# One score tile for the selected tokens, another order of TensorE's work in causal attention, and the modulation products in two groups

## The edit

The scores of the selected tokens now lie in one tile of 128 partitions x 512: heads 0 to 7 on partitions 0 to 63, heads 8 to 15 on 64 to 127. There is one scale, one maximum, one subtraction and one exponential in place of two; four transposes in place of eight; ScalarE and VectorE each copy out half of them; and the value products and the output projection are split by the same two groups. In causal attention the score tile `scores(n, 0)` is issued between the two halves of the value products instead of after them. The last four modulation products of layer 0 stay where the ten were, with a load of their own, and the six of layer 1 go behind the linear attention. The numbers of products of zeros change at several places.

```diff
@@ WARM @@
-    ... "a0 0": 8,  "a0 2": 8, "ln1.2 mean 0": 16, ... "f3 7 0": 10,
+    ... "a0 0": 12,  "a0 2": 8, "ln1.2 mean 0": 4, ... "f3 7 0": 14,
+    "a0 1": 4, "att8 3 scores 1": 4, "f3 8": 2,
-        FILLS = {(8, 25): 4, (8, 33): 4}
+        FILLS = {(8, 25): 4, (8, 33): 4, (8, 7, 0): 2, (8, 7, 1): 2, (8, 8, 0): 3, (8, 8, 1): 2}
@@ a0_pe @@
-            loaded(pe, "wmod_in")
-            mod_pe(pe, [0, 1], 2)
+            loaded(pe, "gates0_in")
+            mod_pe(pe, [0], 2)
@@ first_pe @@
             a0_pe(pe)
+            loaded(pe, "wmod_in")
+            pe.wait_ge(sem("mods_made"), 1)
+            mod_pe(pe, [1])
             ln_pe(pe, 1, 2, X, "ln_x1", 1)
@@ att_pe @@
+            def first_scores(n):
+                ...
+                scores(n, 0)
                     for half in range(2):
+                        if causal and half == 1 and n < steps:
+                            first_scores(n)
                         c = value_at(width, p, half, j)
                         i = nc.tensor.matmul(ps[PV_BANK][64 * half:64 * half + 64, o:T], values[:, c:c + 64], exps[:, ring(v).start + half, o:T],
                 if n < steps:
-                    ...
-                    scores(n, 0)
+                    if not causal or v is None:
+                        first_scores(n)
@@ f3_pe @@
             for g in range(2):
                 pe.wait_ge(sem("f3_qk"), at("f3_qk", g + 1))
-                nc.tensor.matmul(ps[SCORES[g]][:], q4[:, 0:128], key_heads[:, g], start=True, stop=True).then_inc(sem("f3_s"), 1)
+                i = nc.tensor.matmul(ps[4][64 * g:64 * g + 64, :], q4[:, 0:64], key_heads[:, g], start=True, stop=True, tile_position=(0, 64 * g))
+            i.then_inc(sem("f3_s"), 1)
...
-            for n in range(8):
-                if n % 4 == 0:
-                    warm(f"f3 7 {n // 4}")
-                    pe.wait_ge(sem("f3_p"), at("f3_p", n // 4 + 1))
+            warm("f3 7 0")
+            pe.wait_ge(sem("f3_p"), at("f3_p"))
+            for n in range(4):
...
+                for g in range(2):
+                    i = nc.tensor.matmul(ps[7][64 * g:64 * g + 64, 16 * n:16 * n + 16], pT[:, n // 2, 128 * (n % 2) + 64 * g:128 * (n % 2) + 64 * g + 64],
+                                         value_pairs[:, 4 * g + n].rearrange("p e d -> p (e d)"), start=True, stop=True, tile_position=(0, 64 * g))
...
-            nc.tensor.matmul(ps[5][:, 0:128], narrow[:, 0:128], wo4[:], start=True, stop=True).then_inc(sem("f3_wo"), 1)
+            for g in range(2):
+                i = nc.tensor.matmul(ps[5][S, 0:128], narrow[0:64, 64 * g:64 * g + 64], wo4[:, g, :], start=(g == 0), stop=(g == 1))
+            i.then_inc(sem("f3_wo"), 1)
@@ f3_act @@
-            for g in range(2):
-                act.wait_ge(sem("f3_smx"), at("f3_smx", g + 1))
-                nc.scalar.activation(s4[:, 512 * g:512 * g + 512], s4[:, 512 * g:512 * g + 512], ACT.Exp).then_inc(sem("f3_p"), 1)
+            act.wait_ge(sem("f3_smx"), at("f3_smx"))
+            nc.scalar.activation(s4, s4, ACT.Exp).then_inc(sem("f3_p"), 1)
+            act.wait_ge(sem("f3_pt"), at("f3_pt", 1))
+            nc.scalar.activation(pT[:, 0, 0:256], ps[5][:, 0:256], ACT.Copy).then_inc(sem("f3_ptcA"), 1)
@@ f3_dve @@
-            for g in range(2):
-                us = slice(8 * g, 8 * g + 8)
-                dve.wait_ge(sem("f3_s"), at("f3_s", g + 1))
-                ...
+            dve.wait_ge(sem("f3_s"), at("f3_s"))
+            nc.vector.scalar_tensor_tensor(out=s4v, in0=ps[4][:].rearrange("p (u n) -> p u n", n=64), scalar=RS8,
+            ...
+            dve.wait_ge(sem("f3_pt"), at("f3_pt", 2))
+            nc.vector.tensor_copy(pT[:, 1, 0:256], ps[3][:, 0:256]).then_inc(sem("f3_ptcD"), 1)
```

More of the change, by code:

```diff
@@ L315, in build @@
         wqkv4 = sb("wqkv4", [128, 384])
-        wo4 = sb("wo4", [128, 128])
+        wo4 = sb("wo4", [64, 2, 128])
         w14 = sb("w14", [128, 512])
@@ L659, in f0_dve @@
                                     k("half").rearrange("p (o c) -> p o c", o=1).broadcast_to([128, NG // 2, 32]), ALU.mult).then_inc(sem("f0_blocks"), 1)
-            mod_dve(dve, [1, 2, 3], 4, 2)
+            mod_dve(dve, [1, 2, 3], 5, 2)
             for half in range(2):
@@ L1396, in scores @@
                                  start=True, stop=True, tile_position=(r.start, 0)).then_inc(sem("att_s"), 1)
+            def first_scores(n):
+                p = n // 4
+                if n % 4 == 0:
+                    warm(f"att{width} {n} stacks")
+                    if p < 2:
+                        pe.wait_ge(sem("att_stD"), a + units_of(width))
+                        pe.wait_ge(sem("att_stA"), 3 * a + (units_of(width) if p == 0 else 2 * BUILT[width] - units_of(width)))
+                    pairs_loaded(pe, width, p)
+                scores(n, 0)
             for n in range(steps + LAG + PV_LAG + 1):
@@ L1873, in build @@
         xs, x1, x2n, proc = selm[R, 0:128], selm[R, 128:256], selm[R, 256:384], selm[R, 384:512]
-        msel, osel = u[7][R, 0:64], u[7][R, 128:256]
+        msel, osel, by_group = u[7][R, 0:64], u[7][R, 128:256], u[7][:, 256:320]
         narrow = u[8]
@@ L1877, in build @@
         cs, wsel, ssq = small2[R, 172:180], small2[R, 180:181], small2[R, 181:184]
-        smx, ssum, srec = small2[R, 184:200], small2[R, 200:216], small2[R, 216:232]
-        s4 = wide2[R, 8:10].rearrange("p a b -> p (a b)")
+        smx, ssum, srec = small2[:, 184:192], small2[:, 200:208], small2[:, 216:224]
+        s4 = wide2[:, 8]
         q4, pT = wide2[:, 10], wide2[:, 4:6]
@@ L1884, in hot_i @@
             return hot[:, 128 * i:128 * i + 128]
-        SCORES = (4, 3)
+        S = slice(0, KS)
         key_heads = wide2[:, 0:2]
@@ L1958, in f3_pe @@
             i.then_inc(sem("f3_cnt"), 1)
-            for n in range(8):
-                if n % 4 == 0:
-                    warm(f"f3 7 {n // 4}")
-                    pe.wait_ge(sem("f3_p"), at("f3_p", n // 4 + 1))
-                i = nc.tensor.transpose(ps[(5, 4)[n // 4]][:, 128 * (n % 4):128 * (n % 4) + 128], s4[:, 128 * n:128 * n + 128], ident)
-                if n % 4 == 3:
+            warm("f3 7 0")
+            pe.wait_ge(sem("f3_p"), at("f3_p"))
+            for n in range(4):
+                i = nc.tensor.transpose(ps[(5, 3)[n // 2]][:, 128 * (n % 2):128 * (n % 2) + 128], s4[:, 128 * n:128 * n + 128], ident)
+                if n % 2 == 1:
                     i.then_inc(sem("f3_pt"), 1)
             pe.wait_ge(sem("f3_vbd"), at("f3_vbd"))
-            for pair in range(H4 // 2):
-                if pair % 4 == 0:
+            for n in range(4):
+                if n == 0:
                     warm("f3 8")
-                    pe.wait_ge(sem("f3_ptc"), at("f3_ptc", pair // 4 + 1))
-                i = nc.tensor.matmul(ps[7][R, 16 * pair:16 * pair + 16], pT[:, pair // 4, 128 * (pair % 4):128 * (pair % 4) + 128],
-                                     value_pairs[:, pair].rearrange("p e d -> p (e d)"), start=True, stop=True)
+                    pe.wait_ge(sem("f3_ptcA"), at("f3_ptcA"))
+                if n == 2:
+                    pe.wait_ge(sem("f3_ptcD"), at("f3_ptcD"))
+                for g in range(2):
+                    i = nc.tensor.matmul(ps[7][64 * g:64 * g + 64, 16 * n:16 * n + 16], pT[:, n // 2, 128 * (n % 2) + 64 * g:128 * (n % 2) + 64 * g + 64],
+                                         value_pairs[:, 4 * g + n].rearrange("p e d -> p (e d)"), start=True, stop=True, tile_position=(0, 64 * g))
             i.then_inc(sem("f3_o"), 1)
@@ L1976, in f3_pe @@
             pe.wait_ge(sem("f3_on"), at("f3_on"))
-            nc.tensor.transpose(ps[6][:, 0:128], osel, ident).then_inc(sem("f3_ont"), 1)
+            nc.tensor.transpose(ps[6][0:64, 0:128], by_group, ident).then_inc(sem("f3_ont"), 1)
             warm("f3 10")
             pe.wait_ge(sem("f3_ontc"), at("f3_ontc"))
-            nc.tensor.matmul(ps[5][:, 0:128], narrow[:, 0:128], wo4[:], start=True, stop=True).then_inc(sem("f3_wo"), 1)
+            for g in range(2):
+                i = nc.tensor.matmul(ps[5][S, 0:128], narrow[0:64, 64 * g:64 * g + 64], wo4[:, g, :], start=(g == 0), stop=(g == 1))
+            i.then_inc(sem("f3_wo"), 1)
             warm("f3 11")
             pe.wait_ge(sem("f3_h2"), at("f3_h2"))
-            nc.tensor.transpose(ps[4][:, 0:128], x2n, ident).then_inc(sem("f3_h2t"), 1)
+            nc.tensor.transpose(ps[4][:, 0:64], x2n[S], ident[0:64, 0:64]).then_inc(sem("f3_h2t"), 1)
             warm("f3 12")
@@ L2011, in f3_act @@
             nc.scalar.activation(m1[:], ps[5][:], ACT.Copy).then_inc(sem("f3_m1c"), 1)
-            for g in range(2):
-                act.wait_ge(sem("f3_smx"), at("f3_smx", g + 1))
-                nc.scalar.activation(s4[:, 512 * g:512 * g + 512], s4[:, 512 * g:512 * g + 512], ACT.Exp).then_inc(sem("f3_p"), 1)
-            for n in range(2):
-                act.wait_ge(sem("f3_pt"), at("f3_pt", n + 1))
```

(49 more changed lines are left out.)

## The program it belongs to

```python
mod = (silu(c) @ wmod).reshape(8, 6, 1, 128)       # each layer: shifts, scales, gates
h = layernorm(x) * (1 + ca) + sa
x = x + ga * attention(h)                          # ga: sign kept, size at least 0.25
...
# layer 2: 16 heads of 8, causal
attn = softmax(where(causal, q @ k.T * scale, -inf)); out = attn @ v @ w_out + b_out
...
# layer 3, feed-forward: tokens of the highest router weights
x_sel = x[bidx, sel_idx]                           # 63 of 512 tokens
q, kk, v = rope(heads(hn @ wq)), rope(heads(hn @ wk)), heads(hn @ wv)   # 16 heads of 8
a = softmax(q @ kk.T / sqrt(8) + m_sel)
x1 = x_sel + (a @ v) @ wo
x2 = x1 + gelu(rmsnorm(x1) @ w1) @ w2
out = scatter(x2 * w_sel, sel_idx) + x * (1 - sel_mask)
```

## The kernel as it stood

| | before |
|---|---|
| time, median of 3 runs | 334.25 us (334.01 to 336.0) |
| profiled execution | 335.02 us, its slowest core's span 333.3 us |
| spans of the eight cores | 329.4 to 333.3 us |
| TensorE busy, products of zeros included | 309.7 us (93%) |
| products of zeros (L400) | 63.6 us, 444 of them |
| VectorE, ScalarE, GpSimd busy | 191.5, 150.4, 42.1 us |
| value products of the attentions (L1435) | 41.4 us |
| maxima of the causal scores on VectorE (L1591) | 30.3 us busy, 13.4 us idle before them |
| share of the chain that ended last | PE 70%, DVE 17%, ACT 6%, issue 4% |

### One profiled run, no edit

One profiled execution on the slowest core, in us unless ns is written; L12 is line 12 of the kernel. 1 busy time (PEld: TensorE's weight loads), 2 busy tenths in 40 slices (PEclk: granted clock), 3 DMA queues, 4 the chain that ended last, 5 costly groups with the idle time before them and its releaser, 6 DMA issues.

```text
span 333.3 us, 5931 instructions; the slowest of 8 cores (329.4 to 333.3 us)
## 1 busy us (share of the span) xinstructions
PE 309.7 (93%) x2354; PEld 176.7 (53%) x2354; DVE 191.5 (57%) x514; ACT 150.4 (45%) x259; POOL 42.1 (13%) x103
## 2 busy tenths in 40 slices
PE   6999999999899988889899999999989999999996
PEld 4777688377674454223335634446533222867673
DVE  0645745486576768676742467643578740356843
ACT  2413163265344373566875344223745686231140
POOL 8100001300000007243342000000030000000000
PEclk9979999999999999799999999999999999999979
DMA  6999019300063035700000300000453000000000
GB/s 138 324 312 275 3 52 271 121 22 4 4 189 119 2 81 137 163 0 1 2 1 2 126 0 0 2 0 1 92 131 95 0 2 1 0 2 0 3 0 31
DMA packets 14510, 22.56 MB, mean 68 GB/s; under 512 B 3815, under 2 KB 12105, under 8 KB 13770
## 3 DMA queue, kind: packets, MB, share of 16 engines
q1 hardware_dynamic: 14192, 22.04, 23.6%
q10 hardware_dynamic: 290, 0.14, 0.2%
HBM read 18.77 MB, written 4.46 MB: 70 GB/s over the span
## 4 chain that ended last, share of the span: by engine, by line
PE 70%; DVE 17%; ACT 6%; issue 4%; DMA 1%; POOL 1%; DVEq 0%; ACTq 0%; POOLq 0%
PE banks L1435 10%; PE banks L400 9%; PE banks L1395 4%; PE banks L420 3%; DVE banks L1591 3%; PE banks L1415 3%; PE banks L424 2%; PE banks L1673 2%; PE banks L1674 2%; DVE small L1594 2%; DMA const<-in_const 1%; ACT rstd L437 1%; PE banks L597 1%; PE banks L1127 1%; PE banks L571 1%
## 5 line engine op out<-in xcount | busy, mean ns | idle before, releaser
L400 PE MATMUL banks<-zerosb_wide,zerosb 128*128 128x256 bf16 x444 | 63.6, 285 | 1.7 <-POOL zerosb_wide L2439 1.3
L400 PEld LDWEIGHTS banks<-zerosb_wide,zerosb 128*128 128x128 bf16 x444 | 43.5, 103 | 17.7 <-issue 7.0
L1505 ACT ACTIVATE wide<-banks 128x1024 f32<-128x1024 f32 (+3 forms) x48 | 38.5, 811 | 10.2 <-PE banks L1415 9.3
L1435 PE MATMUL banks<-wide 128*64 128x512 f32 (+3 forms) x192 | 41.4, 521 | 0.0
L1591 DVE CUSTOM_DVE_ANT_0 banks<-banks,const 128x128 f32<-128x128 f32 (+3 forms) x64 | 30.3, 515 | 13.4 <-PE banks L1395 12.7
L1395 PE MATMUL banks<-tiles 128*128 128x512 bf16 (+4 forms) x96 | 27.1, 333 | 5.8 <-DVE small L1591 3.9
L1594 DVE TENSOR_REDUCE small<-banks 128x1 f32<-128x512 f32 x32 | 20.4, 685 | 5.5 <-PE banks L1395 5.3
L1395 PEld LDWEIGHTS banks<-tiles 64*128 64x128 bf16 (+1 forms) x96 | 7.8, 94 | 29.4 <-DVE small L1591 13.5
L1415 PE MATMUL banks<-tiles 128*128 128x512 bf16 (+4 forms) x96 | 22.2, 330 | 0.8 <-ACT tiles L1516 0.7
L434 ACT ACTIVATE sq<-banks 128x256 f32<-128x256 f32 x18 | 6.9, 385 | 30.9 <-PE banks L420 30.6
L1435 PEld LDWEIGHTS banks<-wide 128*64 128x64 f32 x192 | 10.1, 136 | 14.1 <-issue 10.5
(11 more groups left out here) (484 smaller groups left out, 557.4 us busy)
## 6 DMA issues: line engine op xcount, KB each, us to landing
tiles<-image SPq DMA_DIRECT2D x20, 128.0 KB, 3.9
f<-in_L_ffn_f SPq DMA_DIRECT2D x1, 2048.0 KB, 15.9
f<-in_f_down SPq DMA_DIRECT2D x1, 2048.0 KB, 21.5
turned<-in_f_turned SPq DMA_DIRECT2D x1, 1728.0 KB, 9.3
wide<-in_wmod SPq DMA_DIRECT2D x1, 1152.0 KB, 9.3
f<-in_stack_const SPq DMA_DIRECT2D x1, 1152.0 KB, 11.7
wide<-in_mask SPq DMA_DIRECT2D x1, 1024.0 KB, 6.3
image<-tiles SPq DMA_DIRECT2D x4, 192.0 KB, 3.3
```

What stands on the lines that cost most here:

```text
L400: nc.tensor.matmul(ps[place["bank"]][:, 0:256], zerosb[:], zerosb_wide[:], start=True, stop=True)
L1435: i = nc.tensor.matmul(ps[PV_BANK][64 * half:64 * half + 64, o:T], values[:, c:c + 64], exps[:, ring(v).start + half, o:T], start=v % (ste ...
L1505: nc.scalar.activation(exps[:, ring(t), o:T], banks[:, t_banks(t), o:T], ACT.Exp).then_inc(sem("att_exp"), 1)
```

## Measured

Slower: a run takes 2.9% more time than it did.

The changed kernel takes 344.06 us, the median of 6 runs (343.9 to 345.82), beside 334.13 us before. The ratio is 1.029, with a 95% interval of 1.026 to 1.032: it is slower by 9.9 us, where 331.5 us was forecast. A few executions took 4 to 5% longer, with a lower granted clock on cores of one die; times and ratios here are of the others alone, and a ratio can differ a little from the quotient of the two medians.

What follows compares the result with a forecast made beforehand. TensorE was taken as busy nearly all the time, partly with products of zeros, so each place was read by what its consumers wait for; 334.25 - 2.1 - 0.1 - 0.5 = 331.5 us, range 328.0 to 336.5.

Steps and rivals of the forecast that it cites:

- a small net gain of 0.5 us over the loop: Causal attention: earlier scores shorten VectorE's waits by more than the halves' possibly lost overlap costs; -0.5 us net.
- the way to a slower end: Causal attention: overlap of halves lost every step, about +1 us per four-step period, +6 us, 338 us; slower by over 1%: 0.18.
- Joining the score groups: Last block: second round of VectorE passes goes (2.06 us), halved transposes, copies, products save 0.5, waiting costs 0.4; -2.1 us.
- The modulation products: Before the product that needs the key features: VectorE finishes them at 17.15, product starts at 17.27; TensorE gains only 0.1 us.

## Review

### Why the prediction was wrong

**The main cause, shown.** The change put the score product of the causal attention between the two halves of a value product. That order alone, in the kernel before, takes 349.06 us in place of 334.12; the changed kernel with that order undone takes 330.43. The two halves use 128 rows and 64 columns of TensorE's array each and ran side by side: for 512 columns 1.01 us together. The score product uses 64 rows and 128 columns. With it in between, each half takes 1.00 us alone. A product of zeros of the same shape in its place does the same (ratio 1.040), and one of the halves' own shape does not (1.003). Half of the score product, on 64 rows and 64 columns, leaves the second half's columns free and still ends the overlap (1.057). The wait for the maxima that goes with the score product, moved there alone, cost less (340.96 us), and in the changed kernel it was met before the first half began. A change of the division of the array between the two halves is what ends their overlap. The three products that did so all take 64 of the 128 rows; one that keeps the 128 rows and divides only the columns otherwise was not tried.

The Trainium skill ("TensorEngine Tiling (Array Packing)", Key Properties) says that changing the tiling mode, and not just the tile, drains TensorE. The traces agree: 1.08 us for both halves with a product of their own tiling between them, and 1.07 us each with one of another.

**The step that failed** was "I take a small net gain of 0.5 us over the loop" of the causal attention: scores that reach VectorE earlier were held to be worth more than the overlap that they might undo. The causal attention lost 13.65 us instead (56.55 to 70.2). The loss of the overlap had been named as the way to a slower end, with 1 us for a period of four steps and 338 us in all, beyond the 336.5 us at which the range ended. Its size was wrong too: a period grew by 2.46 us (5.79 to 8.25), and the 22 steps with a product in between, 5.5 periods, make 13.5 us. By the chain of waits before, the pairs of 512, 384 and 256 columns held 1.01, 0.80 and 0.58 us; after, the chain has twice 1.00, 0.79 and about 0.58 us, and twice 0.36 for 128 columns. The loss at 512 columns, 0.99 us, was near the 0.9 us that had been worked out, but the losses of the four steps are added up, 0.99 + 0.78 + 0.58 + 0.36 = 2.7 us, and VectorE's waits took up little of it, 0.24 us: its idle time before these maxima went up, from 13.4 to 24.8 us. Here a wait for scores was no spare time, as TensorE, which makes the scores, is the engine that grew longer.

**The last block was sized right in sum.** Joining the score groups was forecast at -2.1 us. The median core gained 2.6 us from the scores to the weighted values, lost 0.5 us because VectorE waits for both score products, and the end of the block gave 0.1 us: -2.2 us.

**The modulation products** were forecast at -0.1 us, because VectorE's key features come last before the product that needs them. From the first layer norm to that product the median core took 11.8 us before and after. But the forecast rested on the rows of one core and left out the load of the weights: before, on two of the eight cores the modulation products waited 1.00 and 0.85 us for it, and these cores took 6.5 us from the query product to the product of keys and values, where the others took 5.2 to 5.6. With the six products of layer 1 and their weights out of the way all eight took 5.1 to 5.2. What this gain on single cores gives to the whole time was not separated.

**What stays open.** The changed kernel with the old order gained 3.7 us, of which the last block shows 2.2. In that run the causal attention took 55.3 us on all cores, against 56.55 in the median before, with the same instructions; the gap goes with the granted clock (last section), and whether the other edits keep it up there or the runs differ by chance was not tried. In the changed kernel the 1.45 us between the feed-forward of layer 0 and layer 2, on five cores only, go with a granted clock of 0.82 to 0.91 between 41 and 60 us, where it was 1.00 on all cores before, and are not explained either. The new order alone cost 14.9 us and the other edits gained 3.7; together that is 1.3 us more than the 9.9 us of the whole change, and this was not separated.

### What to carry to other kernels

Two small products that share the array side by side are best kept as a unit: put nothing between them that divides the array in another way (0.16 us of it was enough here), and look for the pair's joint time in the trace (four float32 instructions in 1.01 us here) before moving anything into it. When an order is to feed a waiting engine earlier, first ask what the feeding engine itself loses; here 0.16 to 0.32 us of product in between cost up to 0.99 us. And where a change has several edits, one edit alone and all but that edit, as two runs, split gain from loss at once: +14.9 and -3.7 us.

### What the runs showed of the hardware that was not expected

TensorE let a product overtake one that stood ahead of it in the program. With a product of zeros of the halves' own shape between the two halves of a value product, the four instructions of the halves started between 149.3 and 149.8 us, while the zeros, issued before the second half, started at 150.23. In the four kernels with a product of another division in between, the second half started after that product in every step, on all cores.

TensorE's granted clock fell in the causal attention before the change. This is the busy time by stretch on core 5 (columns: stretch, length, busy us of PE, PEld, DVE, ACT and POOL with counts, granted clock, DMA share, GB/s):

```profile
134.00:136.00 2.00, 1.22 (x7) 0.33 (x7) 2.00 (x9) 1.70 (x3) 0.41 (x1) 1.00 0.83 178
136.00:138.00 2.00, 1.84 (x7) 0.41 (x8) 0.71 (x6) 0.56 (x1) 1.40 (x5) 0.68 0.84 192
138.00:140.00 2.00, 2.00 (x12) 0.65 (x11) 0.87 (x4) 1.44 (x3) 0.00 (x0) 0.50 0.83 219
```

After a stretch in which TensorE was busy for 1.22 of 2.00 us, the clock was down to 0.50, the lower of its two levels (1.2 GHz), and the pair of 512 columns took 1.63 us there in place of 1.08. Seven of the eight cores took 56.5 to 56.6 us for the causal attention in that execution; the eighth, with the clock at 1.00 from 131 us on, took 55.3. The busy time alone does not tell them apart: from 132 to 134 us TensorE was busy for 1.34 us on core 6, whose clock fell, and for 1.34 us on core 7, whose clock did not. In the changed kernel, which has products of zeros at that place, core 5 kept 1.00:

```profile
133.60:135.60 2.00, 1.86 (x11) 0.73 (x11) 1.66 (x8) 1.03 (x2) 0.69 (x4) 1.00 0.83 183
135.60:137.60 2.00, 2.00 (x9) 0.51 (x7) 0.52 (x3) 0.00 (x0) 0.72 (x2) 1.00 0.83 202
```

Whether those products keep it there is not shown: with the old order put back, and without them, all eight cores took 55.3 us as well. By these cores the fall costs 1.3 us (56.6 against 55.3), which is small beside the 13.65 us.
